# Masked attention: where the probabilities are divided by the sum of their row

## The diff under test

GpSimd multiplies each row block of probabilities by the reciprocal of its sum, in place, and the first block of a unit is turned once all four row blocks are multiplied. The reciprocal is made per row block, each in the slot after its exponential. The diagonals, the spreading product, its bank and ScalarE's copy of it are gone, and VectorE copies the attention's output where it multiplied.

```diff
-            def diagonals(u):
-                pool.wait_ge(inv_ready, u + 1)
-                if u:
-                    pool.wait_ge(act_taken, nth["share", u - 1])
+            def shares(u):
                 for t in range(2):
                     for h in range(2):
-                        last = nc.gpsimd.tensor_scalar(diag[:, t, h, :], c.ident[:], rtotal[:, t, h:h + 1], None, ALU.mult)
-                last.then_inc(diag_ready, 1)
+                        pool.wait_ge(inv_ready, u * 4 + t * 2 + h + 1)
+                        rows = prob[:, u % 2, t, h, :]
+                        nc.gpsimd.tensor_scalar(rows, rows, rtotal[:, t, h:h + 1], None, ALU.mult).then_inc(share_ready, 1)
...
-            def shares(u):
-                act.wait_ge(ring_ready, turn["share", u] + 1)
-                if u:
-                    act.wait_ge(att_ready, u)
-                nc.scalar.activation(share[:], bank("share", u)[:, 0:QH], ACT.Copy).then_inc(act_taken, 1)
...
-            def invert(u):
-                dve.wait_ge(exp_ready, u * 4 + 4)
-                nc.vector.reciprocal(rtotal[:], total[:]).then_inc(inv_ready, 1)
+            def invert(u, t, h):
+                dve.wait_ge(exp_ready, u * 4 + t * 2 + h + 1)
+                if u:
+                    dve.wait_ge(share_ready, (u - 1) * 4 + t * 2 + h + 1)
+                nc.vector.reciprocal(rtotal[:, t, h:h + 1], total[:, t, h:h + 1]).then_inc(inv_ready, 1)
...
-                dve.wait_ge(act_taken, nth["share", u])
-                nc.vector.tensor_tensor(att[:, p, half * QH:(half + 1) * QH], pv[u % 2][:, 0:QH], share[:], ALU.mult).then_inc(att_ready, 1)
+                nc.vector.tensor_copy(att[:, p, half * QH:(half + 1) * QH], pv[u % 2][:, 0:QH]).then_inc(att_ready, 1)
...
-                    if slot == SLOTS - 1 and u + 1 < NW:
-                        invert(u + 1)
+                    if exp_of(slot - 1) and u + 1 < NW:
+                        invert(u + 1, *exp_of(slot - 1))
...
                 if kt == 0:
-                    pe.wait_ge(exp_ready, u * 4 + 4)
+                    pe.wait_ge(share_ready, u * 4 + 4)
...
-            def spread_shares(u):
-                pe.wait_ge(diag_ready, u + 1)
-                await_bank("share", u)
-                for t in range(2):
-                    for h in range(2):
-                        last = nc.tensor.matmul(bank("share", u)[h * HD:(h + 1) * HD, t * P:(t + 1) * P], c.ones[:, 0:HD], diag[:, t, h, :],
-                                                start=True, stop=True)
-                last.then_inc(ring_ready, 1)
```

More of the change, by code:

```diff
@@ L1249, in masked_attention @@
     FIRSTS = 1 + len(KEYS)
-    TAKE_SHARE, TAKE_ATT = 3, 1
+    TAKE_ATT = 1
     with Scope(nc, "ma") as s:
@@ L1289, in masked_attention @@
         rtotal = s.sb("rtotal", [P, 2, 2])
-        diag = s.sb("diag", [P, 2, 2, P])
-        share = s.sb("share", [P, QH])
         att = s.sb("att", [P, MP, T])
@@ L1305, in masked_attention @@
         inv_ready = s.sem("inv_ready")
-        diag_ready = s.sem("diag_ready")
+        share_ready = s.sem("share_ready")
         pv_ready = s.sem("pv_ready")
@@ L1347, in taker @@
                 return act_taken if use[2] in (0, 2, 4, 6, 12) else dve_taken
-            return act_taken if use[0] in ("piece", "share") else dve_taken
+            return act_taken if use[0] == "piece" else dve_taken
         def take(*use):
@@ L1371, in masked_attention @@
                         take("S", u + 1, *step, h)
-                if slot == TAKE_SHARE:
-                    take("share", u)
                 for t in outs_of(u, slot):
@@ L1418, in _ @@
             for u, (b, p, half) in enumerate(UNITS):
-                diagonals(u)
+                shares(u)
                 if b + 1 < B and half == 0 and 3 <= p < 3 + TB:
@@ L1469, in _ @@
                         piece(pair(u) + 1, n)
-                    if slot == TAKE_SHARE:
-                        shares(u)
                     if exp_of(slot) and u + 1 < NW:
@@ L1524, in _ @@
                     row_max(0, slot // 2)
-            invert(0)
+            for t in range(2):
+                for h in range(2):
+                    invert(0, t, h)
             dve.wait_ge(based, 1)
@@ L1660, in _ @@
                         output(u - 1, KT - 1)
-                    if slot == TAKE_SHARE:
-                        spread_shares(u)
                     for t in outs_of(u, slot):
```

## What the kernel has to compute

```python
def _L0_xattn_ref(Q, K, V, mask, Wq, bq, Wk, bk, Wv, bv, Wo, bo):
    q = _split_heads(Q @ Wq + bq, DQK)
    k = _split_heads(K @ Wk + bk, DQK)
    v = _split_heads(V @ Wv + bv, DV)
    scores = jnp.einsum('bhqd,bhkd->bhqk', q, k) / jnp.sqrt(jnp.float32(DQK))
    scores = jnp.where(mask[:, None, :, :], -jnp.inf, scores)
    weights = jax.nn.softmax(scores, axis=-1)
    attn = jnp.einsum('bhqk,bhkd->bhqd', weights, v)
    out = attn.transpose(0, 2, 1, 3).reshape(Q.shape[0], Q.shape[1], H * DV)
    return out @ Wo + bo
```

## The kernel as it stood

| What | Value |
|---|---|
| Device time, median of 3 (lowest, highest) | 5486.04 us (5484.14, 5488.83) |
| Span of the profiled execution (its own device time is not on the page) | 5478.3 us |
| Busy: PE / DVE / ACT / POOL | 4889.3 / 2999.6 / 2192.4 / 1082.0 us |
| Products that turn the probabilities (PE), 3328 | 461.4 us, 280 ns each |
| Products with V (PE), 3328 | 457.8 us, 393 ns each |
| Exponentials (ACT), 256 | 414.6 us, 1621 ns each |
| Diagonals (POOL), 256 | 149.7 us, 602 ns each |

### Its profile

How to read it: one execution, slowest core, us unless ns; L and a number is a source line. 1 busy time by engine, 2 the same in 40 slices (tenths; PEclk the granted TensorE clock), 3 DMA queues, 4 the chain that set the end, 5 groups by cost and what they waited for, 6 DMA issues and landing times. The chain is left out here.

```text
span 5478.3 us, 87855 instructions
## 1 busy us (share of the span) xinstructions
PE 4889.3 (89%) x37194; PEld 2798.0 (51%) x37194; DVE 2999.6 (55%) x5866; ACT 2192.4 (40%) x3522; POOL 1082.0 (20%) x671
## 2 busy tenths in 40 slices
PE   6979996999999999999999997477737999999897
PEld 3468885666666666666544443133324333333465
DVE  5767773555555555555400004699966666766350
ACT  5734342444444444444311112555512544445421
POOL 0155553011011011000000000488840000000021
PEclk9989998999999999999999998799978999999898
DMA  2221111000000000000200001000001000000123
GB/s 88 104 90 52 50 48 42 7 10 19 16 7 22 13 10 7 22 7 7 86 0 0 0 0 59 39 23 16 16 5 39 1 13 1 13 1 1 57 81 107
DMA packets 47691, 160.98 MB, mean 29 GB/s; under 512 B 7184, under 2 KB 19024, under 8 KB 38496
## 3 DMA queue, kind: packets, MB, share of 16 engines
q1 hardware_dynamic: 45776, 151.33, 7.7%
q0 software_dynamic: 1536, 4.20, 0.2%
HBM read 111.08 MB, written 44.43 MB: 28 GB/s over the span
## 5 line engine op out<-in xcount | busy, mean ns | idle before, releaser
L1483 DVE CUSTOM_DVE_ANT_0 ma_prob<-ma_ring,ma_mask 128x400 f32<-128x400 f32 (+1 forms) x1024 | 527.3, 572 | 261.4 <-PE ma_ring L1589 261.4
L1937 DVE TENSOR_REDUCE fa_part<-fa_ring 128x1 f32<-128x512 f32 x768 | 486.9, 682 | 219.9 <-PE fa_ring L2061 201.9
L1884 ACT ACTIVATE fa_prob<-fa_ring 128x512 f32<-128x512 f32 (+1 forms) x832 | 441.6, 598 | 406.3 <-PE fa_ring L2061 328.4
L2061 PE MATMUL fa_ring<-fa_K,fa_Q 32*128 32x512 f32 (+1 forms) x2048 | 530.7, 546 | 2.0
L1496 DVE COPY ma_PT<-ma_ring 128x512 f32<-128x512 f32 x512 | 341.9, 689 | 283.7 <-PE ma_ring L1599 283.5
L1599 PE MATMUL ma_ring<-ident,ma_prob 128*128 128x128 f32 (+1 forms) x3328 | 461.4, 280 | 6.7 <-ACT ma_prob L1442 6.7
L2081 PE MATMUL fa_ring<-fa_Qm,fa_K 32*128 32x512 f32 (+1 forms) x1664 | 457.7, 629 | 2.3 <-DVE fa_Qm L1954 2.3
L1613 PE MATMUL ma_pv<-ma_PT,ma_V 128*64 128x256 f32 (+1 forms) x3328 | 457.8, 393 | 0.0
L1409 POOL TENSOR_SCALAR ma_diag<-ident,ma_rtotal 128x128 f32<-128x128 f32 x256 | 149.7, 602 | 1533.6 <-DVE ma_rtotal L1501 1417.5
L2277 PE MATMUL ffn_mid<-ffn_hid,ffn_h 128*128 128x512 f32 x1024 | 441.5, 593 | 9.7 <-DVE ffn_hid L2241 6.3
L1599 PEld LDWEIGHTS ma_ring<-ident,ma_prob 128*128 128x128 f32 (+1 forms) x3328 | 356.9, 141 | 163.0 <-issue 104.5
(11 more groups left out here) (387 smaller groups left out, 7867.4 us busy)
## 6 DMA issues: line engine op xcount, KB each, us to landing
gd_rows<-gp_tile SPq DMA_DIRECT2D x16, 1024.0 KB, 4.2
gd_c_vg<-gd_rows SPq DMA_DIRECT2D x16, 1024.0 KB
moe_w<-in_moe_w SPq DMA_DIRECT2D x16, 1024.0 KB, 7.1
ma_w<-in_ma_w SPq DMA_DIRECT2D x32, 384.0 KB, 3.1
gd_rows<-gp_gate SPq DMA_DIRECT2D x16, 512.0 KB, 5.1
gd_c_qk<-gd_rows SPq DMA_DIRECT2D x16, 512.0 KB
ffn_h<-in_ffn_h SPq DMA_DIRECT2D x2, 4096.0 KB, 22.6
ma_ctxT<-in_ctxT SPq DMA_DIRECT2D x4, 1601.0 KB, 6.7
```

The source lines that it names most:

```text
L1483: nc.vector.tensor_tensor_reduce(prob[:, u % 2, t, h, k0:k0 + width], bank("S", u, t, n, h)[:, 0:width], mask[:, b % 2, half * 2 + t, k0:k ...
L1884: nc.scalar.activation(prob[0:n, (u * KT + kt) % PROBS, j, :], bank("scores", u, kt, j)[0:n, :], ACT.Exp, scale=SCALE).then_inc(p_ready, 1)
L1937: ins = nc.vector.tensor_reduce(part[:, u % 2, t, j, n:n + 1], src[:], AX, ALU.max)
L2061: last = nc.tensor.matmul(bank("chunk", u, i)[:, at * w:(at + 1) * w], Q[rows, b % 2, g, tile * P:(tile + 1) * P], K[rows, b % 2, g, k0:k0 ...
```

## Forecast, written ahead of the run

TensorE was taken to bound the stage. Turning 1.9 us later less 0.74 us saved gave about 1.15 us per unit, 73 us over 63 units: 5486 + 73 = 5559 us, 8 times in 10 within 5530 to 5630 us.

## On the chip

The edit cost 12.5% of the run time.

The changed kernel takes 6173.85 us (median of 4, 6170.57 to 6178.10) against 5487.43 us before: 1.1253 times as long, 95% interval 1.1239 to 1.1266, 686 us more. The profiled execution took 6170.57 us, with a span of 6168.8 us.

A forecast was written before the change was run, and what follows sets the result against it.

The forecast's parts named there:

- The direction: Whole kernel: slower, chance 0.92, as turning starts 1.9 us later per unit; faster had 0.04, within 0.2% 0.04.
- the same reckoning: Per unit: later start of turning behind the fourth block, less 0.74 us saved; about 1.15 us growth, over 63 units.
- two of its other terms: Per unit: TensorE's wait for the last block, turning 1.9 us later, and the spreading product's removal, 0.74 us saved.
- 2.06 us for 1601 columns: GpSimd's multiplication of one row block, estimated from 0.585 us for 128 columns and 1.48 us for 1024.
- the doubt: GpSimd's wide multiplication: the line mixes per-row and fixed scalars; at 3 us a block the kernel ends near 5618 us.
- The queue: GpSimd's first three row blocks should be done before the fourth arrives; beyond 3 us a block the four queue up.
- The clock: TensorE in the stage that changes: granted clock read as full before the change; no term for a fall.
- What went away: TensorE's spreading product, held from 1511.87 to 1512.61: 0.74 us saved per unit, about 47 us over 64 units.

## Looking back

### Why the prediction was wrong

The main cause of the measured outcome is the length of GpSimd's multiplication: a row block of 1601 columns took 4.336 us where the prediction had 2.06 us, 17.3 us for the four of a unit, and TensorE waited 613 us for them. With an addition of 0.0 put behind the multiplication a block took 1.61 us and the kernel 5534.19 us instead of 6173.85.

- **The direction, and where it comes from.** The forecast was a slower kernel, since the last of the four blocks stands between the last exponential and the first turning, and nothing behind it is caught up. That held: with 704 columns multiplied per row, 2.04 us a block, the kernel took 5573.67 us, where the forecast for such a block was 5559 us; with the pair of operations, 1.61 us a block, it took 5534.19 us, where the same reckoning gives 5530 us. That these come so close is in part luck: two of its other terms were too large and cancel. With 1.6 us a block it would have TensorE wait 1.4 us a unit and save 0.74 us; the trace has waits of 1.1 and 1.3 us in turn, and 0.44 us saved.
- **The step that failed: 2.06 us for 1601 columns.** It drew a line through a single multiplication of 128 columns (0.585 us) and a row of another stage with 1024 columns (1.48 us), which multiplies and adds (`tensor_scalar(f[:, k], at(b, 2), -3.0, 1.0, ALU.mult, ALU.add)`). The runs showed that these are two different speeds: a single multiplication takes 0.603 us at 128 columns and 2.843 us at 1024, the pair 1.044 us at 1024. The prediction had named the doubt (it mixed a per-row scalar with a fixed one), but the scalar was not the difference (4330 against 4258 ns); the second operation was. The trace of the kernel before had a row that hinted at it, GpSimd's single multiplications that widen the mask, 4254 ns for 1604 columns:

```profile
L1401 POOL TENSOR_SCALAR ma_mask<-ma_mask 128x1604 bf16<-128x1604 uint8 x16 | 68.1, 4254 | 38.8 <-POOLq L50 37.6
```

- **The queue, called absent.** The first three blocks were to be done before the fourth could start. At 4.33 us they were not: with the fourth alone multiplied the kernel took 5839.93 us, so the three ahead of it cost 334 us. The prediction said that beyond 3 us a block the four would queue, but it gave that no price and its range no room.
- **The clock, left out.** After standing for 8.8 us TensorE came back at half the clock, 1.2 GHz (granted clock 0.50): the first eight products that turn probabilities took 1.97 us against 1.09, and the eight scores behind them 2.50 against 1.62. Kept at work with idle products through the wait, the granted clock was 1.00 and the kernel took 6067.15 us, 107 us less. With waits of 0.9 to 1.7 us in all units but one (704 columns, and the pair of operations) it stayed at 0.99 and 1.00. The Trainium skill ("TensorE: Matmul & The Clock Gate", Part 1) has the array run at 1.2 GHz once it has idled and at 2.4 GHz when it is busy again; the trace agrees, with a granted clock of 0.50 right after the wait and 1.00 from 5 us later.
- **What went away, taken too large.** The spreading products were to save 0.74 us a unit, 47 us. That was read from the start of their weight loads, which run beside the products with V. From those products to the turnings behind them it took 1.46 us before and 1.01 us in the changed kernel, so 0.44 us went away in each unit, 28 us. In the kernel with the pair of operations TensorE stands for 76 us before the first turnings of its units, and 76 - 28 = 48 us is what it is slower by.

Of the 686 us the clock is 107 us, shown by the kernel that keeps TensorE at work. The rest, 579 us, is the wait for GpSimd less what the spreading products had cost: TensorE's idle time in the stage grew by 599 us, and 599 - 28 = 571 us; the last 8 us are not traced.

### What to carry to other kernels

A duration is taken only from a row with the same operations in the same instruction; where an engine's rows differ in the number of operations, a line drawn through two such rows has no meaning, and the nearest row by form (here the widened mask, 4.25 us) outweighs the nearest by name. Before work goes to an idle engine, its four instructions are laid out in time against the moment when the last input is there: total idle time of the engine says nothing about that. A wait that puts TensorE to rest for several microseconds also has to be priced with half the clock for the first work behind it.

### What the runs showed of the hardware

- On GpSimd a multiplication by a scalar alone was 2.7 times slower than a multiplication with an addition behind it: 4330 against 1602 ns for 128 x 1601 float32, and 2774 against 1044 ns for 1024 columns with a fixed scalar. Why is not shown. The Trainium skill ("GPSIMD Engine Reference", section 4.1) calls elementwise operations of one input roughly line-rate there. The pair agrees, at 0.84 ns per column; the single multiplication, at 2.53 ns per column, does not, and the measurement decides.
- The same form, a fixed multiplication with an addition over 1024 columns, took 1.04 us on contiguous rows of the probabilities and 1.48 us in another stage of the kernel. The two differ in their input's layout and in what else runs; which of them counts was not tried.
- The clock can fall after TensorE has started again: 60 products in the wait ended 2.1 us before the turning, eight turnings took 1.09 us, and only the scores behind them slowed, to 2.94 us. Products that ended at least 2.1 us before nearly every wait did gained 10 us, products that lasted to within half a microsecond of the end, in most units, 107 us.
- Short waits can cost as much clock as long ones: with one block of 4.33 us a unit TensorE stood for 3.9 us, and its three large groups (turnings, scores, products with V) were busy 133 us longer than in the kernel before; with waits of 8.8 and 10.4 us it was 116 us.
